# Heads packed through memory ahead of the outer layers' output projection: 128, 128 and 48 rows in place of four times 128

### What is the reference?

```python
attn = jax.nn.softmax(jnp.einsum('bhqd,bhkd->bhqk', q, k) * hd ** (-0.5), axis=-1)
o = jnp.einsum('bhqk,bhkd->bhqd', attn, v).transpose(0, 2, 1, 3).reshape(B, N, C)
o = o @ w_proj + b_proj
x = x + g_msa[:, None, :] * o
```

### Which lines change?

In the layers 0 and 2, for the batches 0 to 2, GpSimd stores every divided `oT` tile to a tensor in memory (`o_rows`, two buffers, heads x 32 rows x 512). Early in the next batch's unit SyncE waits for the four stores and loads the rows back in three transfers: channels 0 to 7 of all 16 heads (128 rows), 8 to 15 (128 rows), and 16, 17 and the row of sums (48 rows). The projection then makes three products a token tile, with weights laid out likewise (`w_dense`, loaded once a layer). Layer 1 and the last batch of each layer keep the four products. ScalarE's next writing of an `oT` buffer waits for the store in place of the projection.

```diff
--- before.py
+++ after.py
@@ -47,6 +47,7 @@
 
 RING = 3
 OS = 6
+DENSE = ((0, 8), (8, 8), (16, 3))
 AHEAD, LEAD = 20, 24
 HIGH, MIDDLE, LOW = range(3)
 SLOTS = {"k": (slice(0, 3), slice(3, 5), slice(5, 6)), "q": (slice(1, 6, 2), slice(2, 5, 2), slice(0, 1))}
@@ -183,6 +184,11 @@
 
 
 NORM = {norm: m for m, norm in enumerate(norm_order())}
+
+
+def packed_unit(l, u):
+
+    return (B - 1) * (l // 2) + u
 
 
 def parts_stored(c):
@@ -292,6 +298,8 @@
         rest = [at(A_SPL + (6 + 2 * i) * N * 2, N) for i in range(2)]
         qk = at(A_QK, TB * 2 * C).rearrange("p (t c) -> p t c", t=TB)
         squares = at(A_SQ, 2 * C)
+        o_dense = at(A_QK, NC3 * N).rearrange("p (c n) -> p c n", c=NC3)
+        w_dense = at(A_QK + NC3 * N * 4, NC3 * C).rearrange("p (c n) -> p c n", c=NC3)
         oT = [at(A_OT + i * N * 4, N) for i in range(OS)]
         rb = [at(A_RB + i * N * 4, N) for i in range(2)]
         mT = [at(A_MT + i * N * 2, N, BF16, p=3 * G) for i in range(2)]
@@ -375,6 +383,7 @@
         scratch = nc.dram_tensor("skew_scratch", [B, D * D], F32, kind="Internal").ap()
         gate_rows = [nc.dram_tensor(f"gate_rows{l}", [B, 2 * C], F32, kind="Internal").ap() for l in range(3)]
         parts_of = {w: [nc.dram_tensor(f"{w}_parts{i}", [C, 6, N], BF16, kind="Internal").ap() for i in range(2)] for w in "qk"}
+        o_rows = [nc.dram_tensor(f"head_rows{i}", [NH, HP, N], F32, kind="Internal").ap() for i in range(2)]
         den = [nc.dram_tensor(f"inverse_sums{i}", [G, N], F32, kind="Internal").ap() for i in range(2)]
 
 
@@ -451,6 +460,9 @@
         s_rec = [sem(f"inverses_stored_{i}") for i in range(2)]
         s_rb = [sem(f"inverses_spread_{i}") for i in range(2)]
         o_ready = sem("heads_ready")
+        s_orow = sem("head_rows_stored")
+        s_dense = sem("head_rows_packed")
+        s_wdense = sem("dense_projection_loaded")
         x1_ready = sem("x_after_attention")
         sq_done = sem("qk_squares")
         sq_read = sem("qk_squares_summed")
@@ -644,9 +656,22 @@
                 store_inverses(i)
                 spread_inverses(i)
 
+            def pack_heads(l, u):
+
+                k = packed_unit(l, u)
+                sp.wait_ge(s_orow, 16 * NG * (k + 1))
+                if k:
+                    wait_read(sp, *((l, "P", u - 1, TB - 1) if u else (0, "P", B - 2, TB - 1)))
+                for c, (d, n) in enumerate(DENSE):
+                    sp.dma_start(o_dense[0:NH * n, c, :], o_rows[k % 2][:, d:d + n, :]).then_inc(s_dense, 16)
+
             def unit_group(l, u, g, more, shift):
 
                 gl = NG * u + g
+                if l != 1 and u == 1 and g == 0:
+                    sp.dma_start(w_dense, dram[LAYERS[l] + "_w_dense"]).then_inc(s_wdense, 16)
+                if l != 1 and u and g == 1:
+                    pack_heads(l, u - 1)
                 i, n = NG * B * l + gl, B * l + u + 1
                 if gl and gl + 2 < NG * B:
                     load_heads(l, gl + 2)
@@ -791,6 +816,13 @@
 
                 pool.wait_ge(s_rb[i % 2], 16 * (i // 2 + 1))
                 nc.gpsimd.tensor_tensor(oT[i % OS], oT[i % OS], rb[i % 2], ALU.mult).then_inc(o_ready, 1)
+                (l, u), g = divmod(i // NG, B), i % NG
+                if l != 1 and u < B - 1:
+                    k = packed_unit(l, u)
+                    pool.wait_ge(o_ready, i + 1)
+                    if k >= 2:
+                        pool.wait_ge(s_dense, 16 * NC3 * (k - 1))
+                    nc.gpsimd.dma_start(o_rows[k % 2][G * g:G * (g + 1)].rearrange("h d n -> (h d) n"), oT[i % OS]).then_inc(s_orow, 16)
 
             def add_projected(l, u, t):
                 wait_read(pool, l, "P", u, t)
@@ -956,7 +988,10 @@
                 act.wait_ge(av_done, TB * (i + 1))
                 if i >= OS:
                     l, u = divmod((i - OS) // NG, B)
-                    filled(act, l, "P", u, TB - 1)
+                    if l != 1 and u < B - 1:
+                        act.wait_ge(s_orow, 16 * (NG * packed_unit(l, u) + (i - OS) % NG + 1))
+                    else:
+                        filled(act, l, "P", u, TB - 1)
                 nc.scalar.activation(oT[i % OS], sums, ACT.Copy).then_inc(o_raw, 1)
 
             def copy_max_rows(l, gl):
@@ -1989,10 +2024,17 @@
             def project(l, u, t):
                 bank = open_bank(l, "P", u, t)
                 pe.wait_ge(s_wproj, 16 * (l + 1))
-                pe.wait_ge(o_ready, NG * (B * l + u + 1))
-                for g in range(NG):
-                    o = oT[(NG * (B * l + u) + g) % OS]
-                    last = mmul(bank[:, 0:C], o[:, t * P:(t + 1) * P], w_proj[:, g, :], start=(g == 0), stop=(g == NG - 1))
+                if l != 1 and u < B - 1:
+                    pe.wait_ge(s_dense, 16 * NC3 * (packed_unit(l, u) + 1))
+                    pe.wait_ge(s_wdense, 16 * (packed_unit(l, 0) // (B - 1) + 1))
+                    for c, (_, n) in enumerate(DENSE):
+                        last = mmul(bank[:, 0:C], o_dense[0:NH * n, c, t * P:(t + 1) * P], w_dense[0:NH * n, c, :],
+                                    start=(c == 0), stop=(c == NC3 - 1))
+                else:
+                    pe.wait_ge(o_ready, NG * (B * l + u + 1))
+                    for g in range(NG):
+                        o = oT[(NG * (B * l + u) + g) % OS]
+                        last = mmul(bank[:, 0:C], o[:, t * P:(t + 1) * P], w_proj[:, g, :], start=(g == 0), stop=(g == NG - 1))
                 last.then_inc(bank_filled(l, "P", u, t), 1)
 
             def gate_product(u):
@@ -2380,6 +2422,10 @@
         pad[:, :, 0:HD] = wp.reshape(NG, G, HD, C)
         pad[0, 0, HD] = bp
         out[n + "_w_proj"] = np.ascontiguousarray(pad.transpose(1, 2, 0, 3).reshape(P, NG, C))
+        dense = np.zeros((P, NC3, C), np.float32)
+        for c, (d, k) in enumerate(DENSE):
+            dense[0:NH * k, c] = pad.reshape(NH, HP, C)[:, d:d + k].reshape(NH * k, C)
+        out[n + "_w_dense"] = dense
         packed = np.zeros((ne, P, W1_W), np.float32)
         for e, w in enumerate(w1.reshape(ne, C, HID)):
             packed[e, :, 0:HID], packed[e, :, HID:2 * HID] = w[0:P], w[P:2 * P]
```

### Where does the old version spend its time?

How to read it: one execution, slowest core, us unless ns; L and a number is a source line. 1 busy time by engine, 2 the same in 40 slices (tenths; PEclk the granted TensorE clock), 3 DMA queues, 4 the chain that set the end, 5 groups by cost and what they waited for, 6 DMA issues and landing times.

```text
span 2222.5 us, 27225 instructions
## 1 busy us (share of the span) xinstructions
PE 2027.8 (91%) x9816; PEld 997.3 (45%) x9816; DVE 1137.9 (51%) x3338; ACT 706.0 (32%) x1244; POOL 302.1 (14%) x385
## 2 busy tenths in 40 slices
PE   5889999999999999999967879788999899999999
PEld 2233433555555656555533324233556224333555
DVE  2666665226666756633336656574212676675201
ACT  1354555121011011011112544455211355556120
POOL 2112211100000000000032222211110012121100
PEclk8899999999999999999978989999999899999999
DMA  7244241311200100100021342431211044341000
GB/s 210 68 121 143 90 118 38 110 37 27 73 3 1 52 0 1 37 6 1 1 82 59 95 128 62 121 84 37 79 57 56 17 130 139 95 124 46 21 11 22
DMA packets 139108, 144.60 MB, mean 65 GB/s; under 512 B 22895, under 2 KB 125395, under 8 KB 137823
## 3 DMA queue, kind: packets, MB, share of 16 engines
q1 hardware_dynamic: 138255, 142.28, 21.5%
q10 hardware_dynamic: 720, 0.59, 0.1%
HBM read 96.43 MB, written 45.31 MB: 64 GB/s over the span
## 4 chain that ended last, share of the span: by engine, by line
PE 74%; DVE 9%; issue 6%; DMA 6%; ACT 2%; POOL 2%; SPq 1%; ACTq 0%; DVEq 0%; POOLq 0%
PE ps L2212 18%; PE ps L2179 16%; PE ps L1985 6%; PE ps L1961 5%; PE ps L1970 5%; PE ps L1995 4%; DVE mx L1141 4%; PE ps L2186 3%; PE ps L1903 3%; PE ps L1877 2%; DMA q_parts<-arena 2%; DMA arena<-arena 2%; DMA arena<-q_parts 1%; PE ps L1907 1%; PE ps L1855 1%
## 5 line engine op out<-in xcount | busy, mean ns | idle before, releaser
L1141 DVE TENSOR_REDUCE mx<-ps 128x1 f32<-128x512 f32 x768 | 502.4, 683 | 298.4 <-PE ps L1961 296.0
L984 ACT ACTIVATE arena<-ps 128x512 f32<-128x512 f32 x768 | 430.5, 600 | 454.5 <-PE ps L1970 451.7
L1961 PE MATMUL ps<-arena 108*128 108x512 bf16 x768 | 306.2, 402 | 59.3 <-DVE mx L1141 39.3
L1970 PE MATMUL ps<-arena 111*128 111x512 bf16 x768 | 297.3, 393 | 27.9 <-DMA arena<-arena 13.5
L2212 PE MATMUL ps<-w_a,arena 128*128 128x288 f32 x1152 | 288.1, 408 | 0.2 <-PE ps L1855 0.2
L2179 PE MATMUL ps<-h2T,w_a 128*128 128x512 f32 x576 | 265.8, 603 | 2.8 <-issue 2.3
L2212 PEld LDWEIGHTS ps<-w_a,arena 128*128 128x128 f32 x1152 | 215.9, 190 | 66.9 <-issue 10.1
L1985 PE MATMUL ps<-arena 128*32 128x512 f32 x1536 | 213.3, 629 | 2.1 <-ACT arena L984 2.1
L1054 ACT ACTIVATE arena<-ps,w_a 128x512 f32<-128x512 f32 x144 | 88.3, 688 | 362.4 <-PE ps L2186 362.4
L1970 PEld LDWEIGHTS ps<-arena 111*128 111x128 bf16 x768 | 74.4, 98 | 244.3 <-ACT arena L984 117.7
L1961 PEld LDWEIGHTS ps<-arena 108*128 108x128 bf16 x768 | 75.3, 99 | 207.4 <-DVE mx L1141 154.7
(11 more groups left out here) (215 smaller groups left out, 1909.4 us busy)
## 6 DMA issues: line engine op xcount, KB each, us to landing
arena<-k_parts SPq DMA_DIRECT2D x48, 432.0 KB
arena<-q_parts SPq DMA_DIRECT2D x48, 432.0 KB
arena<-inverse_sums SPq DMA_DIRECT2D x48, 256.0 KB
q_parts<-arena SPq DMA_DIRECT2D x24, 384.0 KB, 2.9
k_parts<-arena SPq DMA_DIRECT2D x24, 384.0 KB, 3.4
q_parts<-arena SPq DMA_DIRECT2D x24, 256.0 KB, 3.8
k_parts<-arena SPq DMA_DIRECT2D x24, 256.0 KB, 3.6
arena<-in_w_skew SPq DMA_DIRECT2D x8, 576.0 KB, 4.3
```

The source lines that it names most:

```text
L984: nc.scalar.activation(pT[:, step % 2, j * N:(j + 1) * N], ps[:, k % 3, :], ACT.Exp, scale=SCALE).then_inc(exp_done, 1)
L1141: v.tensor_reduce(m[:, t * G + j:t * G + j + 1], psM[:, k % 2, :], AX_X, ALU.max).then_inc(max_done, 1)
L1961: mmul(psM[:, k % 2, :], qT[n % RING][0:KM, j, t * P:(t + 1) * P], kT[n % RING][0:KM, j, :], start=True, stop=True).then_inc(max_mm, 1)
L1970: mmul(ps[:, k % 3, :], kT[n % RING][0:KS, j, kb * P:(kb + 1) * P], qT[n % RING][0:KS, j, :], start=True, stop=True).then_inc(s_mm, 1)
```

### What were the times without the change?

| | |
|---|---|
| median of 3 runs | 2235.0 us (2223.3 to 2240.99) |
| profiled execution | 2224.34 us, span 2222.5 us |
| mean granted clock of TensorE | 0.966 of full speed |
| busy: TensorE, VectorE, ScalarE, GpSimd | 91%, 51%, 32%, 14% of the span |
| chain that ended last | TensorE 74%, VectorE 9%, issue 6%, DMA 6% |

### What did the forecast say?

TensorE was taken to set the pace around the projections. 11.6 us saved by 24 fewer products, less 2 us given back for transfers, made about 10 us off 2235: forecast 2225 us, 8 times in 10 between 2209 and 2242.

### Did it help?

Change in run time: +1.8%.

The changed kernel takes 2271.23 us (median of 6 runs, 2268.18 to 2284.05) against 2232.65 us of the kernel before (6 runs, 2223.3 to 2240.99), a ratio of 1.0182, 95% interval 1.0162 to 1.0202: 1.8% slower, about 40 us. The profiled execution has a span of 2266.4 us.

The account below looks back on a forecast made before the run.

Parts of the forecast that it names:

- the price of the added transfers: 24 stores of 256 KB and six packs of 608 KB through memory were counted to give back 2 us.
- The products are worth their chain time (11.6 us): At the projections, 24 products removed from TensorE's chain at 0.485 us each save 11.6 us, about 0.5%.
- Store and pack have 12 us and fit: Between head division and first projection, two transfers of 4 to 5 us each, about 10 us, fit narrowly in 12 us.
- The pack delays the heads' load by 4 us, at little cost: On SyncE's queue the pack makes the next heads' load start some 4 us later; its first reader runs near the projection.
- A stall costs its length: If the packed rows fit only narrowly, a short TensorE stall may give back 1 to 2 us in some batches.
- The other side, 2255 us with a chance of 0.08: Pack or heads land 4 to 8 us late in all six batches, TensorE stands still; over 1% slower had chance 0.08.
- GpSimd only issues the stores: GpSimd, busy 14% of the span, merely issues the added stores.

Follow-up runs that it names:

- the early packs: The changed kernel with the pack waiting only for the batch's first group's store and reading that group's 128 rows three times: 2237.99 us, ratio 1.0004.

### Why was the prediction wrong?

The forecast was 2225 us, between 2209 and 2242, and the changed kernel takes 2271. The step that failed is the price of the added transfers: I gave 2 us back for them, and they cost some 53 us (the changed kernel stands at 1.0182 of the kernel before, the same kernel with three products and no transfers at 0.9943).

The main cause: the pack (the three transfers that load the stored rows back) stands on SyncE's queue, which works in order, and waits there for GpSimd's last store. The load of the group after next stands behind it and goes out late, 5.3 us in batch 2's unit and 9.0 us in batch 3's (layer 0), together with the pack and, in batch 2's, in one heap with the stores of the next batch's parts. In these units TensorE then stalls 3.7 to 5.9 us at the first projection, in batch 2's for the bank of sums that it writes and in batch 3's for the packed rows, and runs at half clock after it. With the same transfers, four products, and only the packs' issue moved from SyncE to GpSimd, the ratio to the kernel before fell from 1.0186 to 1.0050, about 30 us; with the pack on SyncE's queue waiting only for the first of the four stores, three products and the same bytes, it fell to 1.0004 from 1.0182, about 40 us.

- **The products are worth their chain time (11.6 us): right.** With three products and no transfers the kernel took 2224.49 us against 2236.15, a ratio of 0.9943 (interval 0.9917 to 0.9968), or 12.7 us.
- **Store and pack have 12 us and fit: wrong for the unit of batch 3.** I read the time from division to projection in the unit of batch 1 (13.3 us from the division's start) and took it for all six. In batch 2's it is 13.0, and there the packed rows were in place 7 us before the products; in batch 3's it is 3.4 us. That unit has no next batch to prepare, and its beats come faster: the first projection starts 20.7 us into it, in batch 2's 31.3 us. There, division, store and pack needed 9.7 us, and TensorE waited 5.9 us for the packed rows, though store and pack took only 7.9 us of the 10 I had put.
- **The pack delays the heads' load by 4 us, at little cost: seen and mis-sized, and the larger part of the failure.** The load left 5.3 us late in batch 2's unit, and I did not ask what it would then meet: the stores of the next batch's parts, which left at their old time, now 1.7 us behind the heads in place of 7. The first part took 6.3 us to land in place of 2.9. ScalarE waited for that landing, VectorE's remainder (the rest of q and k after the high part) for ScalarE, and the projection waited 3.7 us for the bank that this remainder frees, while its packed rows had been there for 7 us. That the queue costs this much without any wait for packed rows is shown by the run with four products from the divided heads and all transfers: no product waits for a pack, and it still took 2275.44 us, with a stall of 7.13 us for the heads in batch 3's unit.
- **A stall costs its length: wrong.** After 3.67 us of waiting the granted clock was 0.50, the lower level of 1.2 GHz, for the next 9 us, in which a tile's three products took 3.54 us and not 1.81. Between the beats 20 and 28 of that unit the delay grew by 7.4 us for this stall of 3.67. The four stalls of this kind are 18.5 us long, and in their four units the delay grew by 31.9 us. The Trainium skill, "TensorE: Matmul & The Clock Gate", section "What's actually happening", calls the slow clock the default state and says that activity releases it; the trace agrees, with 0.50 behind the idle time and 1.00 again from 290 us on.
- **The other side, 2255 us with a chance of 0.08: its mechanism came, in four of the six units.** I had the pack or the heads landing late in each of six batches. In batch 1's units the delay at the first projection was only 0.9 and 0.2 us; in the four others it was 7.4 to 9.4 us, since I had left out the clock after a stall and what the heads do to the parts.
- **GpSimd only issues the stores: right.** The kernel before with the 24 stores alone took 2236.28 us against 2236.68.

What stays open: the early packs are 13.6 us slower than three products without transfers (ratios 1.0004 and 0.9943), and the packs on GpSimd's queue are 11 us slower than the kernel before. The stores alone don't make it. Of the 11 us about 5 show at the first projections of batch 2's units, where the pack's bytes move beside the next batch's parts; with the early packs only 2.3 us show at the first projections, and whether the rest of the 13.6 comes from the packs' bytes, their issue or the loads of the dense weights was not separated. Putting these loads behind the heads' load brought nothing (ratio 1.0161, interval 1.0096 to 1.0226). Of the 44 us between the profiled executions before and after some is also spread: that of the kernel before, 2224.34 us, lies near the lowest of its runs (2223.3 to 2240.99), and a delay of some 3 us in batch 1's unit shows in traces of kernels without packs as well.

### What carries over to other kernels?

A transfer that must wait for data holds every transfer behind it on an in-order queue, so place it behind those that are due, or on a queue with nothing urgent behind it. Ask of each transfer that it pushes back which others it will then share the DMA engines with, and follow those until something that TensorE reads. Read a margin in each unit in which it is needed, the last one above all: it lacks the side work that made time for the others. Price a stall of TensorE like these at more than its length: the four here, of 3.7 to 5.9 us, cost 1.6 to 2.0 times theirs, and those of the run with four products, of 2.8 to 7.1 us, 1.2 to 1.4 times.

### What did the runs show of the hardware?

The queue that issues a transfer mattered more than its bytes: 608 KB per batch cost about 30 us more from SyncE's queue than from GpSimd's, though from the latter they left some 4 us later in batch 2's units. From GpSimd's queue all added transfers together cost about 11 us. The Trainium skill, "DMA: Bandwidth & Descriptors", section "Issuing engines are not separate DMA queues", says that starting transfers on several engines only saves the time to initiate them. Here the measurement goes further: SyncE's issue of three packs takes 1.85 us, or 11 us for the six batches, and the 30 us are more than that, as the wait for the stores also leaves SyncE's queue.

The slow clock did not follow each stall in the same way. With the packs on GpSimd's queue TensorE stalled 2.04 us in batch 2's unit of either layer; in layer 0 the granted clock stayed at 1.00 and the delay grew by 2.0 us, in layer 2 the clock was 0.63 on average over the next 4 us and the delay grew by 3.2 us.

GpSimd's record of a store shows 0.58 us while the store landed 2.33 us after its issue in the unit of batch 3, and a median of 5.0 us on the page: the record is not the transfer. The Trainium skill, "Perfetto Trace Analysis", section "DMA Instruction — SWDGE (GPSIMD)", says the same, that the shown end is that of descriptor generation; the trace agrees.
